# Output stage of a cross-attention and expert kernel: gate bias on VectorE, one-pass ranks, another order of splits, another home for the first rows

## The chip, the cores and the metric

The kernel runs on one core of a Trainium2 chip. The metric is the time of one execution in microseconds (us) on the device. TensorE is PE in the profile (its weight loads are PEld), VectorE is DVE, ScalarE is ACT, GpSimd is POOL and SyncE is SP; SP only starts DMAs.

## What is computed

```python
x = x + xattn(layernorm(x), ctx, Wq, Wk, Wv, Wo)   # x: 32 x 56 x 512, ctx: 32 x 1500 x 512
n = layernorm(x)
logits = n @ W_gate + b_gate                        # 8 experts
_, top_idx = top_k(logits, 2)
y_all = relu(einsum('bsd,edh->bseh', n, W_e) + b_e)
x = x + take_along_axis(y_all, top_idx).mean(experts)
```

Attention has 16 heads of 96 that share 4 key and value heads; its keys are the 1500 context rows and the 56 rows of x of the same batch entry. Its output, 1536 wide, is multiplied by Wo to 512.

## The kernel before, in words

There are 32 x 56 = 1792 rows of x. Every large product is made from numbers cut in two parts (hi and lo): hi is the value rounded to the format that PE reads in one pass (fp32r), lo is the rest, and three products hi x hi, hi x lo, lo x hi are added. A plain fp32 product takes PE two passes, an fp32r product one.

The kernel has four stages, each a block in which every engine has its own program. A block ends when all engines are through, and only then do the engines go on.

1. `project` makes queries, keys and values of x.
2. `attend` loops over the 32 batch entries: keys and values of the context (L802, L815), scores, softmax, weighted values (L858 to L883).
3. `combine`, the output stage, works in `OT` = 14 tiles of 128 rows. For tile t: `output` (L1218) makes 36 products of 128x512 of the attended rows with Wo; `norm` (L1121, VectorE) adds x and normalises; `turn` (L1195) transposes the normed rows on PE; `logits` (L1203) makes the gate's scores, four products with the gate weights and one with the bias row; `gate` (L1142, VectorE) picks the two experts; `rank` (L1211) counts on PE, by a triangular matrix `upper` and by the running count `cum`, how many rows went to each expert before; `put` (L1158, VectorE) makes places of that; `scatter` (L1063, POOL) writes the row numbers there by an indirect DMA. PE and VectorE have an order written out by hand: the small products of earlier tiles stand among the 36 of the current one. In `output(t)` they are `logits(t-2)` after the tenth product, `turn(t-1)` near the end and `rank(t-2)` right behind it. The last tile takes two gates.
4. `experts` gathers the rows of each expert in 35 tiles of 128, multiplies (L1493), scatters the results and adds them.

At the end of `attend` POOL splits Wo in six pieces (`split_wo`, lines 143, 146 and 147: one cast and two subtractions) and then the attended rows of tile 0 (L646, L648). These rows come from device memory by `load_rows` (L211) into the home of the pieces, so SP loads them after the sixth split (L603). In `combine` SP's queue loads the rows of tile 1, x, the row sums and the attended rows of the last batch entry, the gate weights and bias, and the expert bias `be` (L997); then it starts, tile by tile, the loads of attended rows, x, expert weights (`load_expert`) and the stores of the tile's results (`store_rows`, L986 and L988). The normed rows have one buffer: VectorE writes it (L1140) only when the store of the tile before has landed. VectorE and ScalarE split the expert bias (L1101, L1173) ahead of the first `norm`. POOL makes constants (L1034 to L1046), normalises the last batch entry, and then alternates between `scatter(t)` and `split_expert`, which cuts 1280 of an expert's 2048 columns per partition in two parts.

Of the kernel before, what the change touches and what calls it, by code (L numbers as in the profile page):

```python
# [23 lines left out]
F32 = mybir.dt.float32  # L24
# [76 lines left out]
EARLY_W, LATE_W = 2 * D + D // 2, D // 2 + D  # L101
LATE_RING, LO_PIECES = 4, 4
# [384 lines left out]
def attend(nc, w, stream, io, scratch):  # L487


    with ExitStack() as ctx:  # L490
# [19 lines left out]
        home = [pr[0:HD, n:n + 2, :].rearrange("p n c -> p (n c)") for n in (2, 0)]  # L510
        pproj = [ctx.enter_context(nc.psum_tensor(f"ps_proj{i}", [P, 512], F32)) for i in range(2)]
# [21 lines left out]
        with nc.Block() as block:  # L533
            @block.sync
            def _(sp):
# [60 lines left out]
                bring_back(B - 2)  # L596
                load_wo(sp, stream, io, RAW)
# [3 lines left out]
                store(B - 1, 1)  # L601

                sp.wait_ge(stream["lo"], (B + 1) * LOADS)  # L603
                sp.wait_ge(att_stored, START + (B - 1) * 16)
                load_rows(sp, scratch, 0, stream["first"], first_loaded)
                for h in range(2, KV):
                    store(B - 1, h)

            @block.gpsimd
            def _(pool):  # L610
# [30 lines left out]
                for n in range(LOADS):  # L641
                    split_wo(pool, stream, n)

                (hi, lo), raw = stream["first_parts"], stream["first"]
                pool.wait_ge(first_loaded, 16)
                pool.tensor_scalar(hi, raw, 1.0, 0.0, ALU.mult, ALU.add).then_inc(stream["first_hi"], 1)  # L646
                pool.wait_ge(stream["first_hi"], 1)
                pool.tensor_tensor(lo, raw, f(hi), ALU.subtract).then_inc(stream["first_lo"], 1)  # L648
# [262 lines left out]
def combine(nc, stream, early, io, scratch):  # L911

    with ExitStack() as ctx:
# [3 lines left out]
        bg = sb("b_gate", [1, E])  # L917
        ident, allones = early["ident"], early["allones"]
        upper = sb("upper", [P, P])
# [9 lines left out]
        att = [stream["first"], sb("att", [P, HT, P])[:]]  # L929
        ats = [[home, sb(f"att_{n}", [P, HT, P], F32R)[:]] for home, n in zip(stream["first_parts"], ("hi", "lo"))]  # L930
        home = [sb(f"last_{n}", [HD, H * Q])[:] for n in ("attended", "inverse")]
        x = sb("x_rows", [P, 2, D])
        stats, mv, std, rstd = sb("stats_g", [P, 6]), sb("mv_g", [P, 2]), sb("std_g", [P, 1]), sb("rstd_g", [P, 1])
# [5 lines left out]
        sels, tot = early["selected"], sb("selected_sum", [P, E])  # L939
# [29 lines left out]
        with nc.Block() as block:  # L969
            @block.sync  # L970
            def _(sp):
# [24 lines left out]
                sp.dma_start(bg[:], io["bg"]).then_inc(small_loaded, 16)  # L996
                sp.dma_start(be_raw, io["be"]).then_inc(b_loaded, 16)  # L997
                load_x(1)
# [4 lines left out]
                for t in range(OT):  # L1003
# [12 lines left out]
                    if t < E:  # L1016
                        load_expert(t)
# [14 lines left out]
            def _(pool):  # L1032
                for ap, value in ((eps, EPS), (ident, 0.0), (allones, 1.0), (upper, 0.0), (cum, 0.0)):
                    pool.memset(ap[:], value).then_inc(consts, 1)  # L1034
                for ap, step in zip(counts, (1, CAP)):
                    pool.iota(ap[:], pattern=[[step, E]], base=0, channel_multiplier=0).then_inc(consts, 1)
                pool.iota(counts[2][:], pattern=[[P, OT], [ROWS, 2]], base=0, channel_multiplier=1).then_inc(consts, 1)
                pool.iota(empty_i, pattern=[[1, P]], base=2 * ROWS, channel_multiplier=P).then_inc(consts, 1)
                pool.wait_ge(consts, 9)
# [3 lines left out]
                pool.affine_select(out=upper[:], in_=upper[:], compare_op=ALU.is_ge, fill=1.0, base=0,  # L1043
                                   pattern=[[-1, P]], channel_multiplier=1).then_inc(consts, 1)
                for dst, src in zip((iota, base, ids), counts):
                    pool.tensor_copy(dst[:], src[:]).then_inc(consts, 1)  # L1046
# [23 lines left out]
                for e in range(2):  # L1070
                    split_expert(e)
                pool.wait_ge(cleared, 16)
                pool.wait_ge(consts, 15)
                for t in range(OT):
                    scatter(t)
                    if t + 2 < E:
                        split_expert(t + 2)

            @block.scalar
            def _(act):  # L1080
# [21 lines left out]
                act.wait_ge(consts, 15)  # L1102
# [11 lines left out]
            def _(dve):  # L1114
# [27 lines left out]
                def gate(t):  # L1142

                    dve.wait_ge(g_done, t + 1)
                    dve.tensor_copy(lg[:], pg[:]).then_inc(logits_ready, 1)
# [29 lines left out]
                for t in range(OT - 1):  # L1175
                    norm(t)
                    if t + 2 < OT:
                        split(t + 2)
                    if t > 1:
                        put(t - 2)  # L1180
# [436 lines left out]
```

## Time and profile before

| | |
|---|---|
| time, median of 3 runs | 3424.66 us (3420.46 to 3425.6) |
| the profiled execution | 3425.12 us, of which the span of the trace is 3423.4 |
| PE busy | 3324.6 us (97%) |
| PEld busy | 3095.0 us (90%) |
| DVE busy | 2038.8 us (60%) |
| ACT busy | 1645.3 us (48%) |
| POOL busy | 1025.0 us (30%) |
| mean granted PE clock | 0.985 of full speed |

A row of a timeline is: start, duration, engine, line of the kernel, operation, output<-inputs, shapes, count; in square brackets the idle time of the engine ahead of it and what ended it. Times count from the start of the span. A clock of 1.00 is 2.4 GHz, 0.50 is 1.2 GHz.

### The profile page before, as it was taken

The numbers are of one execution on the slowest core, as the hardware profiler recorded it, in microseconds if no ns is written. First come the engines' busy times: TensorE is split into PE (matmuls) and PEld (weight loads), VectorE is DVE, ScalarE is ACT, GpSimd is POOL, SyncE is SP. The second block draws the span as 40 slices with busy tenths as digits, with TensorE's granted clock in tenths as the row PEclk, the third lists the DMA queues.
The fourth block names the chain that finished last, engine by engine and source line by source line (L and its number), as shares of the span: only waits on it lengthen the run. The fifth ranks groups of instructions, "written<-read, shape, count | busy, mean of one in ns | idle before, by whom it ended". The sixth has DMA issues, their size and how long they took to land. (4 is left out here: it accounts for less than half of the span.)

```text
span 3423.4 us, 64146 instructions
## 1 busy us (share of the span) xinstructions
PE 3324.6 (97%) x21514; PEld 3095.0 (90%) x21514; DVE 2038.8 (60%) x3003; ACT 1645.3 (48%) x3145; POOL 1025.0 (30%) x838
## 2 busy tenths in 40 slices
PE   8999999999999999999999999999999999989785
PEld 8989999999999999999999999999999999988674
DVE  5346666666666666666666666666666666665444
ACT  3225555555555555555555555555555555542231
POOL 0042222333323333333333222222222233345252
PEclk9999999999999999999999999999999999999887
DMA  6542222222222212222222222222222222217466
GB/s 222 200 142 62 59 60 64 64 64 64 60 62 62 56 51 61 58 60 63 64 63 64 64 64 64 64 60 63 59 58 63 64 64 64 65 56 209 110 197 209
DMA packets 308535, 284.53 MB, mean 83 GB/s; under 512 B 200826, under 2 KB 257650, under 8 KB 308489
## 3 DMA queue, kind: packets, MB, share of 16 engines
q1 hardware_dynamic: 301961, 265.56, 26.8%
q0 software_dynamic: 6528, 18.39, 1.6%
q8 instruction: 26, 0.43, 0.1%
q14 instruction: 20, 0.16, 0.0%
HBM read 208.31 MB, written 75.54 MB: 83 GB/s over the span
## 5 line engine op out<-in xcount | busy, mean ns | idle before, releaser
L815 PE MATMUL ps_proj<-wv_hi,parts 128*125 128x384 f32 x3072 | 875.6, 339 | 0.0
L760 DVE TENSOR_TENSOR probs_lo<-probs,probs_hi 125x448 fp32r<-125x448 f32 (+1 forms) x896 | 680.6, 776 | 275.7 <-ACT probs_hi L687 263.3
L802 PE MATMUL ps_proj<-parts,wk_hi 128*128 128x500 f32 x2304 | 709.8, 389 | 2.9 <-DVEq L715 2.9
L815 PEld LDWEIGHTS ps_proj<-wv_hi,parts 128*125 128x125 f32 x3072 | 559.9, 185 | 5.8
L143 POOL TENSOR_SCALAR parts<-raw 128x1000 fp32r<-128x1000 f32 (+1 forms) x198 | 239.5, 1210 | 958.1 <-PE ps_proj L815 776.7
L679 ACT ACTIVATE probs<-ps_scores 125x448 f32<-125x448 f32 (+1 forms) x896 | 462.9, 517 | 121.2 <-PE ps_scores L863 78.3
L815 PE MATMUL ps_proj<-wv_lo,parts 128*125 128x384 f32 x1536 | 518.4, 338 | 0.0
L802 PEld LDWEIGHTS ps_proj<-parts,wk_hi 128*128 128x128 f32 x2304 | 430.6, 188 | 91.0 <-DVEq L715 3.2
L687 ACT CAST probs_hi<-probs 125x448 fp32r<-125x448 f32 (+1 forms) x896 | 484.1, 540 | 28.3
L666 ACT CAST values_hi<-ps_proj 125x384 fp32r<-125x384 f32 x384 | 184.4, 480 | 645.4 <-PE ps_proj L815 645.4
L729 DVE TENSOR_TENSOR values_lo<-ps_proj,values_hi 125x384 fp32r<-125x384 f32 x384 | 214.1, 558 | 431.8 <-ACT values_hi L666 429.1
L863 PE MATMUL ps_scores<-queries_hi,keys_lo 104*125 104x224 f32 (+1 forms) x1664 | 454.6, 273 | 0.0
L858 PE MATMUL ps_scores<-queries_hi,keys_hi 96*125 96x224 f32 (+1 forms) x1664 | 452.1, 272 | 0.0
L859 PE MATMUL ps_scores<-queries_lo,keys_hi 96*125 96x224 f32 (+1 forms) x1664 | 451.8, 272 | 0.0
L881 PE MATMUL ps_attended<-probs_hi,values_hi 125*97 125x224 f32 x1664 | 447.5, 269 | 1.4 <-DVE probs_lo L760 1.2
L802 PE MATMUL ps_proj<-parts,wk_lo 128*128 128x500 f32 x1152 | 447.8, 389 | 0.0
L882 PE MATMUL ps_attended<-probs_hi,values_lo 125*96 125x224 f32 x1664 | 442.8, 266 | 0.0
L883 PE MATMUL ps_attended<-probs_lo,values_hi 125*97 125x224 f32 x1664 | 442.2, 266 | 0.0
L660 ACT CAST keys_hi<-ps_proj 96x500 fp32r<-96x500 f32 x288 | 165.0, 573 | 499.7 <-PE ps_proj L802 499.7
L198 POOL TENSOR_TENSOR probs<-probs 96x448 f32<-96x448 f32 x31 | 35.7, 1152 | 1209.1 <-DMA probs<-inverse_sums 1209.1
L720 DVE TENSOR_TENSOR keys_lo<-ps_proj,keys_hi 96x500 fp32r<-96x500 f32 x288 | 193.2, 671 | 336.0 <-ACT keys_hi L660 335.6
L863 PEld LDWEIGHTS ps_scores<-queries_hi,keys_lo 104*125 104x125 f32 (+1 forms) x1664 | 306.5, 184 | 2.3
(199 smaller groups left out, 5720.9 us busy)
## 6 DMA issues: line engine op xcount, KB each, us to landing
raw<-in_ctx SPq DMA_DIRECT2D x192, 500.0 KB, 3.6
qk_hi<-proj_out_hi SPq DMA_DIRECT2D x60, 224.0 KB, 2.0
qk_lo<-proj_out_lo SPq DMA_DIRECT2D x60, 224.0 KB, 2.3
queries_hi<-qk_hi SPq DMA_DIRECT2D x32, 336.0 KB, 3.5
queries_lo<-qk_lo SPq DMA_DIRECT2D x32, 336.0 KB, 3.6
att_raw<-attended SPq DMA_DIRECT2D x128, 84.0 KB
probs<-att_raw SPq DMA_DIRECT2D x31, 336.0 KB, 5.8
probs<-inverse_sums SPq DMA_DIRECT2D x31, 336.0 KB, 3.1
```

Of the source, the lines that this page charges most:

```text
L143: pool.tensor_scalar(hi, raw, 1.0, 0.0, ALU.mult, ALU.add).then_inc(stream["hi"], 1)
L679: act.activation(pr[0:R, u % PRING, 0:N], psc[0:R, u % SBANKS, 0:N], ACT.Exp, scale=SCALE).then_inc(exp_done, 1)
L687: act.copy(prs[0][0:R, u % PRING, 0:N], pr[0:R, u % PRING, 0:N]).then_inc(p_hi, 1)
L760: dve.tensor_tensor(prs[1][0:R, u % PRING, 0:N], pr[0:R, u % PRING, 0:N], f(prs[0][0:R, u % PRING, 0:N]), ALU.subtract).then_inc(p_lo, 1)
L802: mm = pe.matmul(pproj[n % 2][:, 0:CS], w["wk"][a][:, j // 3, i * P:(i + 1) * P], ct[v][:, c, j // 3, :], start=(j == 0), stop=(j == 3 * K ...
L815: mm = pe.matmul(pproj[n % 2][0:VT, 0:KD], ct[a][:, t // VTC, j // 3, s], w["wv"][v][:, j // 3, :], start=(j == 0), stop=(j == 3 * KT - 1))
L858: pe.matmul(o, kt[0][:, h, s], q[0][0:HD, c], start=True, stop=False)
L859: pe.matmul(o, kt[0][:, h, s], q[1][:, c], start=False, stop=False)
L863: mm = pe.matmul(o, kt[1][:, h, s], q[0][:, c], start=False, stop=True)
L881: pe.matmul(o, vt_hi[:, t, h], hi, start=(t == 0), stop=False)
L882: pe.matmul(pav[0:HD, h % 2, 0:GQ], vt_lo[:, t, h], hi, start=False, stop=False)
L883: mm = pe.matmul(o, vt_hi[:, t, h], lo, start=False, stop=(t == NVT))
```

## The change

- The rows of tile 0 are loaded over the home of the value weights' hi part, as soon as the last value projection is done, and POOL splits them after the third piece of Wo, the lo part in three subtractions. The sixth piece of Wo is split in `combine`, behind POOL's first constants; tile 0's products wait for the pieces one by one. The load of the expert bias moves behind that split.
- The gate bias is spread over 128 partitions by its DMA and added by VectorE when it takes the scores out of PSUM; the bias product is gone.
- `upper`, `allones`, `tot` and `cum` become fp32r, so each rank product takes one pass.
- In `output(t)` `rank(t-2)` now stands behind the seventh product, `turn(t-1)` behind the nineteenth, `logits(t-1)` behind the twenty-eighth. VectorE does `norm(t)`, `put(t-1)`, `split(t+2)`, `gate(t)`. So a gate runs one tile earlier than before, and the last tile has one.
- POOL splits an expert ahead of the scatter of tile t-1, for t in `EXPERT_AT`; the loads follow the same list.

```diff
 EARLY_W, LATE_W = 2 * D + D // 2, D // 2 + D
+EXPERT_AT = (0, 1, 3, 4, 6, 7, 9, 10)
...
         home = [pr[0:HD, n:n + 2, :].rearrange("p n c -> p (n c)") for n in (2, 0)]
+        first = f(w["wv"][0][:]).rearrange("p k c -> p (k c)").rearrange("p (k r) -> p k r", r=P)
...
                 bring_back(B - 2)
+
+                sp.wait_ge(proj_done, B * NPROJ)
+                sp.wait_ge(att_stored, START + (B - 1) * 16)
+                load_rows(sp, scratch, 0, first, first_loaded)
...
                     load_wo(sp, stream, io, n)
-                store(B - 1, 1)
-
-                sp.wait_ge(stream["lo"], (B + 1) * LOADS)
-                sp.wait_ge(att_stored, START + (B - 1) * 16)
-                load_rows(sp, scratch, 0, stream["first"], first_loaded)
-                for h in range(2, KV):
+                for h in range(1, KV):
...
                 pool.wait_ge(proj_done, B * NPROJ)
-                for n in range(LOADS):
+                for n in range(LOADS - 1):
                     split_wo(pool, stream, n)
-
-                (hi, lo), raw = stream["first_parts"], stream["first"]
-                pool.wait_ge(first_loaded, 16)
-                pool.tensor_scalar(hi, raw, 1.0, 0.0, ALU.mult, ALU.add).then_inc(stream["first_hi"], 1)
-                pool.wait_ge(stream["first_hi"], 1)
-                pool.tensor_tensor(lo, raw, f(hi), ALU.subtract).then_inc(stream["first_lo"], 1)
+                    if n == RAW - 1:
+                        (hi, lo), third = stream["first_parts"], HT // 3
+                        pool.wait_ge(first_loaded, 16)
+                        pool.tensor_scalar(hi, first, 1.0, 0.0, ALU.mult, ALU.add).then_inc(stream["first_hi"], 1)
+                        pool.wait_ge(stream["first_hi"], 1)
+                        for i in range(3):
+                            k = slice(i * third, (i + 1) * third)
+                            op = pool.tensor_tensor(lo[:, k], first[:, k], f(hi[:, k]), ALU.subtract)
+                        op.then_inc(stream["first_lo"], 1)
...
         wg = sb("w_gate", [P, KT, E])
-        bg = sb("b_gate", [1, E])
+        bg = sb("b_gate", [P, E])
         ident, allones = early["ident"], early["allones"]
-        upper = sb("upper", [P, P])
+        upper = sb("upper", [P, P], F32R)
...
-        att = [stream["first"], sb("att", [P, HT, P])[:]]
+        att = [stream["rows"], sb("att", [P, HT, P])[:]]
...
         x = sb("x_rows", [P, 2, D])
+        upper_f = x1[:, 1, 0:P]
...
         topf = sb("top_index_f", [P, E])
-        sels, tot = early["selected"], sb("selected_sum", [P, E])
+        sels, tot = early["selected"], sb("selected_sum", [P, E], F32R)
...
                 sp.dma_start(wg[:], io["wg"]).then_inc(small_loaded, 16)
-                sp.dma_start(bg[:], io["bg"]).then_inc(small_loaded, 16)
+                sp.dma_start(bg[:], io["bg"].broadcast_to([P, E])).then_inc(small_loaded, 16)
+                load_x(1)
+                sp.wait_ge(stream["lo"], (B + 1) * LOADS)
                 sp.dma_start(be_raw, io["be"]).then_inc(b_loaded, 16)
-                load_x(1)
...
                         sp.dma_start(f(be[E:2 * E, :]), be_lo).then_inc(b_moved, 16)
-                    if t < E:
-                        load_expert(t)
+                    if t in EXPERT_AT:
+                        load_expert(EXPERT_AT.index(t))
...
             def _(pool):
-                for ap, value in ((eps, EPS), (ident, 0.0), (allones, 1.0), (upper, 0.0), (cum, 0.0)):
-                    pool.memset(ap[:], value).then_inc(consts, 1)
+                for ap, value in ((eps, EPS), (ident, 0.0), (allones, 1.0), (upper_f, 0.0), (cum, 0.0)):
+                    pool.memset(ap[:].bitcast(F32), value).then_inc(consts, 1)
...
                 pool.iota(empty_i, pattern=[[1, P]], base=2 * ROWS, channel_multiplier=P).then_inc(consts, 1)
+                split_wo(pool, stream, LOADS - 1)
...
                                    pattern=[[-1, P]], channel_multiplier=1).then_inc(consts, 1)
-                pool.affine_select(out=upper[:], in_=upper[:], compare_op=ALU.is_ge, fill=1.0, base=0,
+                pool.affine_select(out=upper_f, in_=upper_f, compare_op=ALU.is_ge, fill=1.0, base=0,
                                    pattern=[[-1, P]], channel_multiplier=1).then_inc(consts, 1)
+                pool.wait_ge(consts, 12)
+                pool.tensor_copy(upper[:], upper_f).then_inc(consts, 1)
...
-                for e in range(2):
-                    split_expert(e)
                 pool.wait_ge(cleared, 16)
-                pool.wait_ge(consts, 15)
-                for t in range(OT):
-                    scatter(t)
-                    if t + 2 < E:
-                        split_expert(t + 2)
+                pool.wait_ge(consts, 16)
+                for t in range(OT + 1):
+                    if t in EXPERT_AT:
+                        split_expert(EXPERT_AT.index(t))
+                    if t > 0:
+                        scatter(t - 1)
...
                 act.copy(be[0:E, :], be_raw).then_inc(b_hi, 1)
-                act.wait_ge(consts, 15)
+                act.wait_ge(consts, 16)
...
                     dve.wait_ge(g_done, t + 1)
-                    dve.tensor_copy(lg[:], pg[:]).then_inc(logits_ready, 1)
+                    dve.tensor_tensor(lg[:], pg[:], bg[:], ALU.add).then_inc(logits_ready, 1)
...
                     dve.tensor_copy(pos[:, t, :], spots[:, t, :]).then_inc(placed, 1)
-                    dve.tensor_tensor(cum[:], cum[:], tot[:], ALU.add).then_inc(cum_ready, 1)
+                    dve.tensor_tensor(cum[:], f(cum[:]), f(tot[:]), ALU.add).then_inc(cum_ready, 1)
...
                 dve.tensor_tensor(be_lo.bitcast(F32R), be_raw, f(be[0:E, :]), ALU.subtract).then_inc(b_lo, 1)
-                dve.wait_ge(consts, 15)
-                for t in range(OT - 1):
+                dve.wait_ge(consts, 16)
+                dve.wait_ge(small_loaded, 32)
+                for t in range(OT):
                     norm(t)
+                    if t > 0:
+                        put(t - 1)
...
                         split(t + 2)
-                    if t > 1:
-                        put(t - 2)
-                    if t > 0:
-                        gate(t - 1)
-                put(OT - 3)
-                gate(OT - 2)
-                norm(OT - 1)
-                put(OT - 2)
-                gate(OT - 1)
+                    gate(t)
...
                     for k in range(KT):
-                        pe.matmul(pg[:], xt[:, k, :], wg[:, k, :], start=(k == 0), stop=False)
-                    pe.matmul(pg[:], allones[0:1, :], bg[:], start=False, stop=True).then_inc(g_done, 1)
+                        mm = pe.matmul(pg[:], xt[:, k, :], wg[:, k, :], start=(k == 0), stop=(k == KT - 1))
+                    mm.then_inc(g_done, 1)
...
                     n = 3 * HT
-                    last = t == OT - 1
                     for j in range(n):
+                        if t == 0 and j % (3 * WOT) == 0:
+                            pe.wait_ge(stream["lo"], B * LOADS + j // (3 * WOT) + 1)
...
                                        start=(j == 0), stop=(j == n - 1))
-                        if t > 1 and j == n // 4:
-                            logits(t - 2)
-                        if t > 0 and j == (n - 14 if last else n - 6):
+                        if t > 1 and j == n // 6:
+                            rank(t - 2)
+                        if t > 0 and j == n // 2:
                             turn(t - 1)
-                        if t > 1 and j == n - 6:
-                            rank(t - 2)
-                            if last:
-                                logits(t - 1)
+                        if t > 0 and j == 3 * n // 4:
+                            logits(t - 1)
...
-                pe.wait_ge(stream["lo"], (B + 1) * LOADS)
...
                 output(0, stream["first_parts"])
-                pe.wait_ge(consts, 15)
+                pe.wait_ge(consts, 16)
...
                 pe.wait_ge(table, 10)
-                pe.matmul(prow, row[:], allones[0:1, 0:1], start=True, stop=True).then_inc(row_turned, 1)
+                pe.matmul(prow, row[:], f(allones[0:1, 0:1]), start=True, stop=True).then_inc(row_turned, 1)
...
         stream = {
-            "raw_full": raw, "first": raw[:].rearrange("p n c -> p (n c)")[:, 0:HH].rearrange("p (k r) -> p k r", r=P),
+            "raw_full": raw, "rows": raw[:].rearrange("p n c -> p (n c)")[:, 0:HH].rearrange("p (k r) -> p k r", r=P),
...
             "be": sb("be", [2 * E, D], F32R), "b_moved": sem("be_moved"),
-            "ident": sb("ident_g", [P, P]), "allones": sb("all_ones", [P, P]),
-            "ids": sb("token_ids_f", [P, 2 * OT]), "pos": sb("places", [P, OT, 2], U32), "cum": sb("cumulated", [P, E]),
+            "ident": sb("ident_g", [P, P]), "allones": sb("all_ones", [P, P], F32R),
+            "ids": sb("token_ids_f", [P, 2 * OT]), "pos": sb("places", [P, OT, 2], U32), "cum": sb("cumulated", [P, E], F32R),
...
```

## Rows read from the trace of the kernel before

**Rows 1.** Windows by stage: tiles 0 to 2, 3, 4 to 12, and 13
```profile
core 0: us, PE busy (x) PEld busy (x) DVE busy (x) ACT busy (x) POOL busy (x), PEclk, DMA share, GB/s
3070.90:3105.10 34.20, 30.88 (x130) 25.32 (x131) 13.77 (x23) 8.11 (x9) 13.86 (x24) 0.90 0.80 245
3105.10:3117.30 12.20, 12.20 (x56) 10.05 (x55) 5.95 (x19) 2.24 (x3) 4.70 (x5) 0.86 0.54 183
3117.30:3212.00 94.70, 94.70 (x488) 79.76 (x487) 55.15 (x171) 20.20 (x27) 42.94 (x46) 1.00 0.70 170
3212.00:3224.10 12.10, 12.04 (x65) 9.92 (x63) 6.05 (x30) 0.88 (x2) 3.15 (x4) 1.00 0.52 174
```

**Rows 2.** Timeline of POOL, from the first split of Wo to the constants
```profile
3030.76 1.06 POOL L143 TENSOR_SCALAR parts<-raw 128x1024 fp32r<-128x1024 f32 x1 [39.10 <-PE ps_proj L815]
...
3033.40 1.68 POOL L147 TENSOR_TENSOR parts<-raw,parts 128x512 fp32r<-128x512 f32 x1
...
3065.19 1.47 POOL L646 TENSOR_SCALAR wk_hi<-raw 128x1536 fp32r<-128x1536 f32 x1 [4.90 <-DMA raw<-att_t]
3066.75 3.42 POOL L648 TENSOR_TENSOR wk_lo<-raw,wk_hi 128x1536 fp32r<-128x1536 f32 x1
3070.48 0.10 POOL L1034 MEMSET eps_g<- 128x1 f32 x1 [0.31 <-POOLq L533]
...
3071.65 0.29 POOL L1040 CAST empty_places<-x 120x128 f32<-120x128 int32 x1
```

**Rows 3.** Timeline of SP's queue, four of its issues around the opening
```profile
2991.69 0.35 SPq L205 DMA_DIRECT2D att_t<-probs  x1
...
3062.76 0.28 SPq L558 DMA_DIRECT2D row_sums<-attended  x1
...
3073.46 0.28 SPq L997 DMA_DIRECT2D raw<-in_be  x1
...
3088.51 0.72 SPq L988 DMA_DIRECT2D xn_rows<-xn_g  x1
```

**Rows 4.** Timeline of PE, its first product and its wait in tile 2
```profile
3070.97 1.19 PE L1223 MATMUL ps_o<-parts,wk_hi 128*128 128x512 f32 x2 [8.97 <-PEq L533]
...
3101.95 0.38 PE L1214 MATMUL ps_rank<-selected_sum,upper 128*128 128x8 f32 x1 [3.25 <-DVE selected_sum L1156]
```

**Rows 5.** Timeline of ACT, the cast of the expert bias
```profile
3078.09 0.62 ACT L1101 CAST be<-raw 8x512 fp32r<-8x512 f32 x1 [1.32 <-DMA raw<-in_be]
```

**Rows 6.** Timeline of DVE, norm of tile 0 and end of tile 1's
```profile
3081.12 0.69 DVE L1128 TENSOR_TENSOR x<-ps_o,x_rows 128x512 f32<-128x512 f32 x1 [1.70 <-PE ps_o L1223]
...
3084.78 0.55 DVE L1140 TENSOR_SCALAR xn_g<-x,mv_g,rstd_g 128x512 f32<-128x512 f32 x1
...
3095.97 0.55 DVE L1140 TENSOR_SCALAR xn_g<-x,mv_g,rstd_g 128x512 f32<-128x512 f32 x1 [3.81 <-DMA xn_rows<-xn_g]
```

**Rows 7.** Timeline of PE, turn and rank of tile 3, gate in tile 4
```profile
3115.22 0.60 PE L1200 MATMUL ps_t<-ident_g,xn_g 128*128 128x128 f32 x4
3115.65 0.29 PE L1214 MATMUL ps_rank<-selected_sum,upper 128*128 128x8 f32 x2
...
3116.02 0.48 PE L1223 MATMUL ps_o<-parts,att_hi 128*128 128x512 f32 x1
...
3116.57 0.64 PE L1223 MATMUL ps_o<-parts,att_hi 128*128 128x512 f32 x2
...
3117.27 0.62 PE L1223 MATMUL ps_o<-parts,wk_hi 128*128 128x512 f32 x2
...
3119.54 0.96 PE L1208 MATMUL ps_g<-w_gate,xt_g 128*128 128x8 f32 x8
3120.43 0.38 PE L1209 MATMUL ps_g<-b_gate,all_ones 1*128 1x8 f32 x2
3120.74 0.50 PE L1223 MATMUL ps_o<-parts,wk_hi 128*128 128x512 f32 x1
```

**Rows 8.** Timeline of PE after the last product
```profile
3230.84 0.59 PE L1209 MATMUL ps_g<-b_gate,all_ones 1*128 1x8 f32 x2
3233.19 0.60 PE L1214 MATMUL ps_rank<-selected_sum,upper 128*128 128x8 f32 x2 [1.76 <-DVE selected_sum L1156]
```

## The prediction

> **What bounds the kernel now.** I read the windows by stage first, then the timelines of POOL, SP and PE around the places where PE stands still. Up to 3062 us PE is full with attention, which the change leaves alone. The output stage runs from 3070.9 to 3224.1 and PE sets its pace: in tiles 4 to 12 it is busy for all of 94.70 us, at full clock [rows 1]. What lies around that is waiting. PE stands still for 8.97 us until the block opens, and 3.25 us in tile 2, where the rank waits for the selection [rows 4]; the mean clock is 0.90 in tiles 0 to 2 and 0.86 in tile 3, so part of each ran at 1.2 GHz instead of 2.4 GHz [rows 1]. After the last product a serial chain remains (norm, turn, gate, rank, places, scatter) [rows 8].
>
> Why the block opens late: POOL's six splits of the output weights fill 3030.76 to 3060.29 (the next row's start less its 4.90 idle), then it waits for the first rows, splits them (1.47 + 3.42), and opens the block 0.31 later, at 3070.48 [rows 2]. SP's last store of attention was issued at 3062.76 and took 0.28 [rows 3]: without the first rows everybody but POOL is done at 3063.04.
>
> **First rows, and five splits instead of six.** The load can go at 3030.76, when the last value projection ends: the attended rows of the batch before were sent off at 2991.69 [rows 3], 39 us earlier. It is one DMA moved ahead of `load_wo(RAW)` and three stores on SP, issued at a time when SP waits anyway. POOL then has 5 x 4.92 (the mean of six: 29.53 / 6) = 24.6 plus the first rows. Alone these took 1.47 + 3.42 = 4.9; beside VectorE's subtractions a third of them takes up to 1.68 [rows 2], so 2.2 + 3 x 1.68 = 7.3 at most (1.47 x 1.5 for the cast, an estimate). POOL ends at 3030.76 + 29.5 to 31.9 = 3060.3 to 3062.7, under SP's 3063.04. So SP opens the block, at 3063.04 + 0.31 = 3063.35: **-7.1 us**. The Trainium skill (SBUF — State Buffer, Who interferes with whom) says that a VectorE instruction with two SBUF inputs and a GpSimd instruction that reads SBUF exclude each other for a whole instruction. By that rule the upper figure holds, and were VectorE to win each time, the boundary would be POOL's again; that is a rival below.
>
> **The sixth split and tile 0.** It runs after nine constants (1.17 us [rows 2]), so it is ready by 3063.35 + 1.2 + 4.9 = 3069.4. PE starts 0.49 after the opening [rows 2, 4], at 3063.84, and needs that piece only after 30 products. Three products take 0.70 [rows 7], 0.23 each: 3070.8. No wait. All 36 are done at 3072.1 (at half clock in the beginning, as before, 1.6 later).
>
> **Tiles 1 and 2.** The bias rows `be` are now loaded behind the sixth split; VectorE and ScalarE both wait for them before tile 0's norm. From issue to ScalarE's cast took 4.63, the cast 0.62 [rows 3, 5], VectorE's part about as much (estimate). That gives norm 0 a start between 3072.1 (the product) and 3069.4 + 4.6 + 1.3 = 3075.3; I take 3074.2, as the queue is emptier than it was. Norm 0 lasts 4.21 (3081.12 to 3085.33 [rows 6]): 3078.4. PE reaches the turn of tile 0 after 19 products, at 3076.5: **a new stall of 1.9**. Turn 0.43 and gate 0.89 [rows 7], 17 products 3.9, refills 0.2: tile 1 ends at 3083.8.
> Tile 2: seven products, the rank, twelve products: PE stands at the turn of tile 1 at 3088.4. VectorE writes those rows only when the store of tile 0's has landed: issued 18.03 after the opening, 7.46 later in use [rows 2, 3, 6]. SP's queue keeps its order there but for `be`, which I charge with 0.5: 3063.35 + 18.5 + 7.46 + 0.55 = 3089.9, **a stall of 1.5**. With 5.4 behind it tile 3 starts at 3095.3 instead of 3105.1. So -9.8 up to here: 7.1 from the boundary, 2.7 since two stalls of 3.4 replace 3.25 of waiting and most of the slow clock.
>
> **Tiles 3 to 13.** A tile now takes 94.70 / 9 = 10.52 [rows 1]. The bias on VectorE takes two passes off PE, 3120.43 to 3120.74 = 0.31; the add replaces a copy of the same 128x8 and costs nothing. The rank's four passes take 0.37 (3115.65 to 3116.02) [rows 7]; half of them saves 0.18, but as the rank no longer follows the turn, one more refill is paid, 0.09 (the two products after 3116.02 take 0.55 instead of 0.46): -0.09. I find 10.1. Tile 3, 12.2 at a mean clock of 0.86, comes to 10.1 too: -2.1. Tiles 4 to 12: 9 x 0.42 = -3.8. Tile 13 takes 12.1 because it holds two gates [rows 1]; with one, -2.0.
> Split and load of the experts move to later tiles; POOL was idle there and its last scatter, which ends the stage, keeps its place. But a split can now lie beside VectorE's gate. The rank asks for the gate 16 products (3.7) after PE's part of it ends, and the gate takes 1.76 [rows 8]; less 0.3 of handover the margin is 1.6. I allow +1.2 in all (bounds 0, and 6 x 0.6).
>
> **Tail.** The two bias passes at half clock, 0.59 [rows 8], and half of the rank's, 0.3: -0.9.
>
> **Sum.** -9.8 - 2.1 - 3.8 - 2.0 + 1.2 - 0.9 = -17.4. The profiled execution took 3425.12 (span 3423.4), 0.46 above the median shown: 3425.1 - 17.4 - 0.5 = **3407.3**. What a measurement of this kernel can tell from no change is about 0.2%, 6.8 us.
>
> **Rivals.**
> A, the clock falls at the new stalls. For: after 3.25 us of standing it was at half speed, and tile 3 lost 12.2 - 10.5 = 1.7 to it [rows 1, 4]. Against: the new stalls are half as long. Two or three times 1.7: 3410.7 to 3412.4. The Trainium skill (TensorE: Matmul & The Clock Gate, A second HAM failure mode) tells of a kernel whose small pauses between groups of products kept its clock swinging; by that, A would hold. Chance 0.18.
> B, no new stall and no overlap, if `be` and the store land sooner in an emptier queue: 3.4 + 1.2 better, 3402.7. Chance 0.10.
> C, POOL still opens the block, because its splits are held up by VectorE for longer. At most the first rows take twice 7.3: 3070.0, and the 7.1 shrink to nothing: 3411 to 3414.4. Against: six splits in the same company stayed at 4.92. Chance 0.08.
> D, slower: the rank, now at the seventh product, waits for the gate in every tile. Margin 1.6; the gain of 17.4 is gone once the gate is late by 1.45 beyond it in all 12 tiles, a gate of 4.8 instead of 1.76. Were each as late as tile 2's (3.25 and 1.7 of clock): 12 x 5 - 17 = +43, 3467. For: the selection was awaited once [rows 4]. Against: that came from the late norm, whose rows waited 3.81 for a store [rows 6]. Chance 0.04.
> E, nothing is won, as the experts' stage waits for something that doesn't move: 3424.7. Against: its start follows the last tile's scatter. Chance 0.05.
>
> **The numbers.** Forecast 0.55, so A, B and C make faster 0.91, E same 0.05, D slower 0.04. The range of 3401 to 3416 takes in the forecast with its bounds, B, A and C.
>
> **What would show it.** After: the block opening near 3063.4 with SP's store last; PE's first product half a us behind it; a wait of PE at the turn in tiles 1 and 2 with VectorE's normed rows as releaser, and none for the weights; 10.1 per tile from tile 4; no matmul of the gate bias; one gate in tile 13. Wrong would be a POOL split as the last thing before the opening, a clock under 1.00 in tiles 1 to 3, or idle time of PE ahead of the rank.

## The result, and the profile after

The changed kernel takes 3405.2 us (median of 4 runs, 3404.47 to 3410.28), the kernel before 3422.96 beside it (4 runs, 3420.46 to 3425.6): a ratio of 0.9952 [0.9938, 0.9967], 17.8 us faster. The forecast was 3407.3 and 17.4 us. The profiled execution of the changed kernel was the longest of its four (3410.28 us, span 3408.5), so its trace shows 14.9 us of gain. A second profiled execution of the same kernel (3407.27 us, span 3405.5; run after_again below) is set beside it where the two differ, and they differ in just the places where the forecast was off.

POOL's timeline answers to [rows 2]: the first split of Wo, the first rows split ahead of the last pieces of Wo, the opening, the sixth piece, and the first instruction of the next block.

```profile
3030.06 1.06 POOL L144 TENSOR_SCALAR parts<-raw 128x1024 fp32r<-128x1024 f32 x1 [39.31 <-PE ps_proj L819]
...
3043.95 2.69 POOL L647 TENSOR_SCALAR wk_hi<-wv_hi 128x1536 fp32r<-128x1536 f32 x1
3046.72 4.80 POOL L651 TENSOR_TENSOR wk_lo<-wv_hi,wk_hi 128x512 fp32r<-128x512 f32 x3
...
3059.98 1.66 POOL L148 TENSOR_TENSOR parts<-raw,parts 128x512 fp32r<-128x512 f32 x1
3064.03 0.10 POOL L1040 MEMSET eps_g<- 128x1 f32 x1 [2.40 <-POOLq L535]
...
3067.48 1.27 POOL L148 TENSOR_TENSOR parts<-raw,parts 128x512 fp32r<-128x512 f32 x1
...
3227.04 0.15 POOL L1350 MEMSET incl<- 128x64 f32 x1 [4.04 <-POOLq L974]
```

POOL is done at 3061.64 and then idles 2.40 until the block opens at 3064.03, 6.45 before the old opening. SP's queue, answering to [rows 3], shows who opens it: its last store ends at 3063.54.

```profile
3029.87 0.41 SPq L212 DMA_DIRECT2D wv_hi<-att_t  x1
...
3063.25 0.29 SPq L560 DMA_DIRECT2D row_sums<-attended  x1
...
3068.78 0.30 SPq L1004 DMA_DIRECT2D raw<-in_be  x1
...
3084.07 0.51 SPq L993 DMA_DIRECT2D xn_rows<-xn_g  x1
```

PE's timeline [rows 4, 7]: first product, turn of tile 0, gate, rank, and the two longest waits at later turns ahead of the last tile.

```profile
3064.52 1.19 PE L1227 MATMUL ps_o<-parts,wk_hi 128*128 128x512 f32 x2 [2.03 <-PEq L535]
...
3080.20 0.65 PE L1203 MATMUL ps_t<-ident_g,xn_g 128*128 128x128 f32 x4
...
3082.79 0.95 PE L1211 MATMUL ps_g<-w_gate,xt_g 128*128 128x8 f32 x8
3083.60 0.48 PE L1227 MATMUL ps_o<-parts,att_hi 128*128 128x512 f32 x1
...
3087.16 0.17 PE L1217 MATMUL ps_rank<-selected_sum,upper 128*128 128x8 f32 x1
3087.19 0.25 PE L1219 MATMUL ps_rank<-cumulated,all_ones 128*128 128x8 f32 x1
3087.30 0.48 PE L1227 MATMUL ps_o<-parts,wk_hi 128*128 128x512 f32 x1
...
3092.36 0.66 PE L1203 MATMUL ps_t<-ident_g,xn_g 128*128 128x128 f32 x4 [2.06 <-DVE xn_g L1148]
...
3133.77 0.66 PE L1203 MATMUL ps_t<-ident_g,xn_g 128*128 128x128 f32 x4 [1.21 <-DVE xn_g L1148]
```

The first product still starts 0.49 behind the opening. The turn of tile 0 waits for nothing that counts; the next turn waits 2.06, another 1.21. From the gate's first matmul to the next product it is now 0.81 (before 1.20 [rows 7]), and the two rank passes take 0.14 from the first to the next product (before 0.37).

The windows by stage [rows 1]: tiles 0, 1, 2, 3, then 4 to 12, and 13.

```profile
core 0: us, PE busy (x) PEld busy (x) DVE busy (x) ACT busy (x) POOL busy (x), PEclk, DMA share, GB/s
3064.50:3075.60 11.10, 11.08 (x37) 8.89 (x38) 2.93 (x3) 2.10 (x2) 5.60 (x16) 0.73 0.62 170
3075.60:3085.50 9.90, 9.87 (x49) 7.93 (x48) 5.31 (x14) 3.54 (x4) 2.25 (x2) 1.00 0.79 221
3085.50:3098.10 12.60, 10.54 (x53) 8.58 (x53) 6.43 (x17) 2.36 (x3) 9.29 (x9) 1.00 0.89 292
3098.10:3107.90 9.80, 9.65 (x49) 7.74 (x48) 7.21 (x22) 2.25 (x3) 6.61 (x6) 1.00 0.73 181
3107.90:3200.50 92.60, 90.17 (x452) 74.06 (x451) 62.10 (x171) 20.30 (x27) 55.39 (x48) 1.00 0.76 186
3200.50:3210.60 10.10, 10.10 (x53) 8.22 (x51) 4.48 (x21) 0.88 (x2) 1.92 (x2) 1.00 0.63 209
```

Tile 0 took 11.1 us at a mean clock of 0.73; the window of tile 2 is 12.6 long, and PE was idle for 2.06 of it; in tiles 4 to 12 PE is idle for 2.43 of 92.6. VectorE's timeline [rows 6] shows why: the norm of tile 0, the normed rows of tile 1 behind a store, and the gate of tile 1.

```profile
3075.94 0.69 DVE L1136 TENSOR_TENSOR x<-ps_o,x_rows 128x512 f32<-128x512 f32 x1 [0.83 <-PE ps_o L1227]
...
3091.76 0.55 DVE L1148 TENSOR_SCALAR xn_g<-x,mv_g,rstd_g 128x512 f32<-128x512 f32 x1 [3.73 <-DMA xn_rows<-xn_g]
...
3096.81 0.86 DVE L1159 CAST top_index_f<-top_index 128x8 f32<-128x8 uint32 x1
3097.71 1.63 DVE L1162 TENSOR_SCALAR selected<-iota_f,top_index_f 128x8 f32<-128x8 f32 x2
...
3099.49 0.69 DVE L1136 TENSOR_TENSOR x<-ps_o,x_rows 128x512 f32<-128x512 f32 x1
...
3133.17 0.55 DVE L1148 TENSOR_SCALAR xn_g<-x,mv_g,rstd_g 128x512 f32<-128x512 f32 x1 [2.12 <-DMA xn_rows<-xn_g]
```

The norm of tile 0 waited last for PE's product, not for the expert bias. The normed rows of tile 1 waited 3.73 for the store of tile 0's, issued at 3084.07 and landed 7.7 later. The cast and the two comparisons of the gate took 0.86 and 1.63, beside POOL's split of an expert.

Cut at the opening, at the norms of tiles 3, 12 and 13 and at the opening of the next block (3241.58 before), the gain is, in us:

| stretch | forecast | after | after_again |
|---|---|---|---|
| opening of the output stage | -7.1 | -6.45 | -5.27 |
| opening to the norm of tile 3 | -4.8 | -2.80 | -1.75 |
| tiles 4 to 12 | -2.6 | -2.12 | -5.64 |
| tile 13 | -2.0 | -2.19 | -2.19 |
| tail | -0.9 | -0.98 | -1.49 |
| sum | -17.4 | -14.5 | -16.3 |

Of the first row's -6.45 and -5.27, -0.70 and +0.16 lie ahead of POOL's first split of Wo (3030.76 before, 3030.06 in after, 3030.92 in after_again), where the change does nothing: the boundary itself gave -5.75 and -5.43.

The rest of each trace's gain lies in the experts' stage, which the change does not touch: its length was 181.8 before, 181.5 and 180.3 after.

### The profile page after: what moved, and what is told of

Read it like the earlier page. It is cut to its first block and busy times, and to the rows that moved or that the text cites. A ratio compares the mean times of both kernels' runs of the same rounds, so it can differ in the third digit from the quotient of the medians.

```text
span 3408.5 us, 64036 instructions
## 1 busy us (share of the span) xinstructions
PE 3314.8 (97%) x21457; PEld 3083.7 (90%) x21457; DVE 2048.1 (60%) x3003; ACT 1645.9 (48%) x3145; POOL 1037.8 (30%) x841
```

## The experiments

They came in three groups, each on one chip with its own runs of the kernel before: 3422.17 us beside first_only, order_only, two_xn and no_lo; 3424.8 beside order_plain, bias_only, keep_clock and four_splits; 3423.25 beside the last four.

**first_only**: the boundary alone (first rows over the value weights' home, five splits, the sixth behind the constants, `be` behind it), on the kernel before.
```diff
+                load_rows(sp, scratch, 0, first, first_loaded)
                 load_wo(sp, stream, io, RAW)
...
-                for n in range(LOADS):
+                for n in range(LOADS - 1):
```


> The kernel before with only the first rows' new home, the sixth piece of Wo split in the output stage and the expert bias loaded behind it; gate, ranks and order as before. Theory (the parts add): the block opens about 6 us earlier and the rest of the stage shifts with it, so 5 to 7 us off the kernel before, 3416 to 3418. Rival (what the boundary gives is lost again to the half clock in tile 0 and to the wait for the store of the normed rows): 2 to 3 us off, 3420 to 3421.

3416.27 us, 0.9983 [0.9974, 0.9992]: -5.9. The block opened at 3064.16, 6.3 earlier, but the rank in tile 2, in the old order, paid a part back:

```profile
3097.62 0.60 PE L1219 MATMUL ps_rank<-selected_sum,upper 128*128 128x8 f32 x2 [5.26 <-DVE selected_sum L1161]
```

That wait was 3.25 before [rows 4]. PE reached this rank 6.3 earlier (3092.36, before 3098.70), but VectorE finished the selection only 4.3 earlier, behind normed rows that had waited 4.72 for a store (before 3.81 [rows 6]): 2.0 of the gain went into the wait, and 0.9 came back in tile 3, which took 11.3 instead of 12.2.

**order_only**: the changed kernel with the old boundary.
```diff
-                load_rows(sp, scratch, 0, first, first_loaded)
...
-                for n in range(LOADS - 1):
+                for n in range(LOADS):
...
+                load_rows(sp, scratch, 0, stream["rows"], first_loaded)
```


> The changed kernel with the old boundary (first rows behind six splits, expert bias not behind a split). Theory (the parts add): the gate bias, the one-pass ranks and the new order give 11 to 13 us, 3410 to 3412; block opening as before. Rival (the order only works because the stage starts earlier): under 8 us, above 3415.

3409.28 us, 0.9964 [0.9951, 0.9978]: -12.9. The block opened at 3070.54 as before, and PE's only wait in tiles 0 to 12 was 1.03 at one rank. The two halves add to -18.8, the whole gave -17.8 and -17.1: they are nearly independent, and about two thirds of the gain come from the order, the bias and the rank.

**order_plain** and **bias_only** split that larger half: the kernel before with the new order alone, and with the bias on VectorE alone.
```diff
-                        if t > 1 and j == n // 4:
-                            logits(t - 2)
-                        if t > 0 and j == (n - 14 if last else n - 6):
+                        if t > 1 and j == n // 6:
+                            rank(t - 2)
+                        if t > 0 and j == n // 2:
                             turn(t - 1)
...
+                        if t > 0 and j == 3 * n // 4:
+                            logits(t - 1)
```


> The kernel before with only the new order of gate, turn, rank, places and expert splits; bias still on PE, ranks still fp32, old boundary. Theory (the order moves the wait of tile 2 away, spares the half clock behind it and the second gate of the last tile): tile 2's wait for the selection falls from 3.3 us to under 1.5, the last tile has one gate; 5 to 8 us off the kernel before. Rival (the order alone is worth nothing, the passes spared on PE make all of the 12.9 us of the order with bias and ranks): within 2 us of the kernel before.


```diff
-                    dve.tensor_copy(lg[:], pg[:]).then_inc(logits_ready, 1)
+                    dve.tensor_tensor(lg[:], pg[:], bg[:], ALU.add).then_inc(logits_ready, 1)
...
-                    pe.matmul(pg[:], allones[0:1, :], bg[:], start=False, stop=True).then_inc(g_done, 1)
```


> The kernel before with only the gate bias added by VectorE. Theory (0.31 us of PE per tile and 0.59 in the tail): 4 to 5 us off the kernel before. Rival (PE's products wait for something else, so that spared passes turn into waiting): under 2 us off.

order_plain: 3418.74 us, 0.9983 [0.9974, 0.9992], -6.1. Tile 2's wait for the selection is gone; PE waits 0.27 and 0.96 at two early turns instead. Its tiles 4 to 12 take 94.7 together, as before, so its gain lies in tiles 0 to 3 (3.5 less) and in tile 13 (1.3 less). bias_only: 3421.2 us, 0.9989 [0.998, 0.9998], -3.6, a little under what was expected. What is left of order_only, 12.9 - 6.1 - 3.6 = 3.2, would be the one-pass rank, which was not tried alone. PE's timeline of bias_only, a gate and one wait:

```profile
3121.14 0.96 PE L1209 MATMUL ps_g<-w_gate,xt_g 128*128 128x8 f32 x8
3121.95 0.48 PE L1224 MATMUL ps_o<-parts,wk_hi 128*128 128x512 f32 x1
...
3169.88 0.39 PE L1215 MATMUL ps_rank<-selected_sum,upper 128*128 128x8 f32 x2 [2.04 <-DVE selected_sum L1156]
```

and VectorE's, ahead of that wait:

```profile
3165.07 0.55 DVE L1140 TENSOR_SCALAR xn_g<-x,mv_g,rstd_g 128x512 f32<-128x512 f32 x1 [3.35 <-DMA xn_rows<-xn_g]
```

The gate is 0.81 long instead of 1.20. But in one tile the normed rows waited 3.35 for a store, the rank behind them 2.04, and five tiles' saving of 0.39 was gone.

**two_xn** and **two_xn_again**: the changed kernel with a second buffer for the normed rows, in a free part of the stream's home. The late loads of the experts wait for the last reader of it.
```diff
-        xn = sb("xn_g", [P, D])
+        xn = [stream["raw_full"][:].rearrange("p n c -> p (n c)")[:, 3 * D:4 * D], sb("xn_g", [P, D])[:]]
...
-                    if t > 0:
-                        dve.wait_ge(xn_stored, 16 * t)
+                    if t >= 2:
+                        dve.wait_ge(xn_stored[s], t // 2 * 16)
```


> The changed kernel with a second buffer for the normed rows, so that no norm waits for the store of the tile before. Theory (the waits of PE at the turns of tiles 1, 5 and 7 come from that store): these waits of 2.1, 1.2 and 0.6 us go, 3 to 4.5 us off the changed kernel, 3401 to 3402. Rival (the traffic or the gate is late next): 0 to 1.5 us off, with PE waiting for something else in the same tiles.

> The changed kernel with a second buffer for the normed rows, once more. Theory: the single buffer costs the changed kernel 3 to 4.5 us, all of it at turns that wait for a store. So 3 to 4.5 us under the changed kernel on the same chip. Rival, that the first figure (3.8) was a difference between chips or calls: under 2 us.

> The changed kernel once more, on the chip of the runs beside it, so that these can be set against it directly. 3404.5 to 3406.5, 17 to 20 us under the kernel before; it is the zero line of the other runs of this group.

two_xn: 3401.42 us (3400.09 to 3402.83), 0.994 [0.9926, 0.9954]. two_xn_again, beside after_again, 3403.89 (3400.84 to 3405.35), 0.9939 [0.9925, 0.9953], against 3406.17 (3404.86 to 3407.97), 0.9949 [0.9936, 0.9963], for the changed kernel itself. So the median falls by 2.3 in the direct comparison, under the 3 to 4.5 expected and above the rival's 2, and by 3.8 in the first; the intervals of the ratios overlap, so the size of the gain is open. What the second buffer removes is plain in two_xn's windows and VectorE's timeline:

```profile
3104.00:3203.00 99.00, 99.00 (x502) 82.71 (x500) 63.95 (x190) 21.16 (x29) 57.07 (x50) 1.00 0.77 184
```

```profile
3087.94 0.55 DVE L1151 TENSOR_SCALAR xn_g<-x,mv_g,rstd_g 128x512 f32<-128x512 f32 x1
```

The window holds tiles 4 to 13 and PE is busy for all of it; a tile takes 9.89 (norm of tile 3 at 3104.39, of tile 13 at 3203.33). The normed rows of tile 1 wait for no store. From the opening to the norm of tile 3 it is 41.7 (two_xn_again 42.3), in after 44.2 and in after_again 45.2; the steady tiles are no shorter than after_again's 9.90, so the gain lies in the first tiles. In two_xn_again the rank of tile 1 waited 0.80 for the selection, so the gate is next in line.

**no_lo**: the changed kernel with the lo parts of six experts filled with zeros instead of subtracted, so that six experts' products with their lo parts add nothing. It takes part of POOL's reading away from beside VectorE's gate.
```diff
-                        op = pool.tensor_tensor(lo[:, c], raw[:, c], f(hi[:, c]), ALU.subtract)
+                        if e < 2:
+                            op = pool.tensor_tensor(lo[:, c], raw[:, c], f(hi[:, c]), ALU.subtract)
+                        else:
+                            op = pool.memset(f(lo[:, c]), 0.0)
```


> The changed kernel with the lo parts of experts 2 to 7 set to zeros by POOL in place of the subtraction. Theory (POOL's subtractions hold VectorE up at the gate, but the margin covers it): VectorE's two selections fall from 0.9 to 1.6 back to 0.36 us, the time stays within 1 us of the changed kernel. Rival (the late gates set the pace of the tiles, 10.29 instead of 10.0): 2 to 2.5 us off, tiles 4 to 12 at 10.0.

3403.87 us, 0.9951 [0.9937, 0.9964], the ratio of the changed kernel itself (0.9952 and 0.9949). As expected, the gate's two comparisons fell to 0.36 to 0.43 us from tile 2 on. Tiles 4 to 13 took 10.03 each, between after's 10.26 and after_again's 9.90. The contention with the subtractions is real (below), but what it costs the kernel is less than these runs can tell. Late stores are still there with these quick gates; VectorE's timeline of no_lo, the normed rows of tile 11:

```profile
3189.19 0.55 DVE L1151 TENSOR_SCALAR xn_g<-x,mv_g,rstd_g 128x512 f32<-128x512 f32 x1 [2.25 <-DMA xn_rows<-xn_g]
```

**keep_clock** and **four_splits** ask what tile 0's half clock is worth: six filler products ahead of the boundary; or four pieces of Wo split in attention, and two behind the opening.
```diff
+                pe.wait_ge(proj_lo, START + B * NPROJ)
+                for n in range(FILL):
+                    pe.matmul(pproj[0][0:VT, 0:2 * GQ], kt[0][:, 0, 0:VT], q[0][0:HD, 0:2 * GQ], start=True, stop=True)
```


> The changed kernel with six idle products behind the last weighted values, which fill part of the time in which PE stands still before the output stage opens. Theory (tile 0's half clock lies beside VectorE's and SP's start of the stage: row sums, tile 1's split, bias rows, and the store that tile 1 waits for): tile 0's products take 8.4 instead of 11.1 us, but PE then waits at the turn of tile 0 or 1, and the time is 0 to 1 us better. Rival (the half clock is on the path): 2 to 3 us better.


```diff
-                for n in range(LOADS - 1):
+                for n in range(LOADS - 2):
...
-                split_wo(pool, stream, LOADS - 1)
+                for n in range(LOADS - 2, LOADS):
+                    split_wo(pool, stream, n)
```


> The changed kernel with four pieces of Wo split in attention and two in the output stage. Theory (POOL's subtractions hold up VectorE's in the last us of attention, and PE waits for them): the two or three waits of PE at the end of attention shrink from 1.6 us to about 1.1, the opening comes 0.3 to 0.8 us earlier, and the time improves by as much or stays. Rival (the fifth piece comes late for tile 0 and the constants behind it too): 0.5 to 2 us slower.

Both 3406.46 us (0.995 [0.9936, 0.9963] and 0.995 [0.9937, 0.9964]): no difference to the changed kernel. keep_clock did not do what it was made for. PE stood 0.81 instead of 2.03, but its first product took 1.19 all the same, the clock was back at 1.00 only from 3069 on, and tile 0 took 9.87, as in traces without the filler (below). four_splits is the telling one. PE's timeline:

```profile
3062.19 0.70 PE L1228 MATMUL ps_o<-parts,wk_hi 128*128 128x512 f32 x2 [2.03 <-PEq L535]
...
3071.65 0.74 PE L1228 MATMUL ps_o<-parts,wk_hi 128*128 128x512 f32 x2 [2.37 <-POOL parts L148]
...
3079.30 0.65 PE L1204 MATMUL ps_t<-ident_g,xn_g 128*128 128x128 f32 x4 [1.46 <-DVE xn_g L1149]
...
3091.24 0.66 PE L1204 MATMUL ps_t<-ident_g,xn_g 128*128 128x128 f32 x4 [1.84 <-DVE xn_g L1149]
```

The first product takes 0.70: full clock. The block opened at 3061.70 and tile 0 had 8.6 us of work instead of 11.1. So it was ahead of after by 2.3 at the opening (0.3 to 0.8 were expected) and 2.5 more in the work of tile 0, but at the norm of tile 3 by only 1.1 (3107.09 against 3108.22): the rest went into the three waits, 2.37 for the last piece of Wo, 1.46 and 1.84 at the two turns (after waited 2.06 at the second). This is the forecast's tile 0 at full clock, with the forecast's two stalls (1.9 and 1.5) and a wait for Wo that the forecast did not have.

**two_xn_clock** and **two_xn_four** repeat both edits on top of the second buffer.

> Two buffers for the normed rows, and six filler products at the end of attention, which cut PE's standing at the boundary from 2.03 to 0.81 us and its half-clock stretch from 6.7 to about 3.3. Theory (the slow clock of tile 0 costs the changed kernel nothing since the store sets the pace of the first tiles; with the second buffer that cover is gone): 1 to 2 us under the kernel with two buffers alone. Rival (tile 0's clock is not worth anything here, because the turn of tile 0 waits for the norm in either case): within 0.7 us of it.

> Two buffers for the normed rows, and four pieces of the output weights split in attention, two behind the opening. With one buffer this opened the block 1.5 us sooner and held tile 0 at full clock, but PE waited 2.4 for the last piece and 1.5 and 1.8 at the next two turns, and the time was that of the changed kernel. Theory: of the three waits the one at the second turn is the store's and goes with the second buffer, the other two stay: 0 to 2 us under the kernel with two buffers alone. Rival (the wait for the piece and for the expert bias swallow all of it): 0 to 2 us above it.

3402.69 us (3401.15 to 3405.07), 0.9941 [0.9927, 0.9954], and 3400.07 us (3399.39 to 3406.63), 0.9939 [0.9926, 0.9953]. two_xn_clock is within the spread of two_xn_again. This time the filler held the clock, and its PE timeline shows where the time went:

```profile
3064.34 0.70 PE L1234 MATMUL ps_o<-parts,wk_hi 128*128 128x512 f32 x2 [0.81 <-PEq L536]
...
3074.48 0.70 PE L1234 MATMUL ps_o<-parts,att_hi 128*128 128x512 f32 x2 [1.71 <-DVE att_lo L1134]
...
3080.22 0.65 PE L1210 MATMUL ps_t<-ident_g,raw 128*128 128x128 f32 x4 [1.06 <-DVE raw L1155]
```

Full clock in tile 0, then 1.71 of waiting for the rows of tile 1 to be split and 1.06 at the turn: what feeds the first tiles is not ready sooner, whatever PE does. In two_xn_four the waits at both turns are gone, not only that at the second as expected; PE waited 0.90 for the last piece of Wo and 1.72 ahead of tile 1, behind POOL's constants. It has the lowest median of all, but its runs spread over 7 us, and against two_xn its interval tells nothing apart. The three kernels with two buffers lie 19 to 23 us under the kernel before and some 2 to 6 under the changed one; their order is open.

## Why the prediction was right, and where it was not

**What bounds the kernel: right.** PE sets the pace of the steady tiles, and the boundary and the early waits were the rest. The halves measured alone (first_only, order_only) give the forecast's two groups of terms, 7.1 and 10.3, as 5.9 and 12.9. That the forecast gain came within 0.4 us of the measured 17.8 and 17.1 is partly luck: the boundary and the first tiles gave less than forecast, the steady tiles of after_again 3.0 more.

**First rows and five splits: right mechanism, 1.4 too much.** SP opens the block. The first rows took 2.69 + 4.80 = 7.5 (alone 4.9 before), a little over the upper bound of 7.3, and it did not matter for the opening as POOL was 2.4 early. The Trainium skill (SBUF — State Buffer, Who interferes with whom) says that a VectorE instruction with two SBUF inputs contends with a GpSimd instruction that reads SBUF; the 7.5 against 4.9 agrees. But the forecast left the end of attention where it was, and the contention works both ways.

Count from POOL's first split, which the last value projection releases. The forecast opens the block 32.6 behind it. It opened 33.94 to 34.29 behind it in six traces with the new boundary (after, after_again, first_only, two_xn, two_xn_again, no_lo), and 39.71 to 39.87 behind it in four with the old one (before, order_only, order_plain, bias_only): 5.8 apart in the mean, not 7.1. In after the 1.4 are these: PE's last product of attention ended 32.43 behind the first split (before 31.24), 1.2 later, and from the end of SP's last store to the opening it took 0.49, where the forecast had 0.31. The longer POOL splits beside VectorE, the later attention ends: POOL was done 26.95 behind its first split in four_splits, 29.53 before and 31.58 in after, and PE's last product ended at 30.16, 31.24 and 32.43. PE's waits for VectorE's lo parts of the probabilities near the end go the same way: none in four_splits, 0.40 and 0.76 before, 0.28, 0.76 and 0.52 in after.

**The sixth split: right.** It was ready at 3068.75 (forecast 3069.4), and PE did not wait for it.

**Tile 0: this step failed.** The forecast's sum has the 36 products done at 3072.1, 8.3 behind the first; the 1.6 more that it names in brackets for the half clock went into no term. In after they were done at 3075.6: the clock was at half up to 3070.4, which cost 2.8 (11.05 from the first product to tile 1's). That is a long case, shared with two_xn (11.00); after_again took 10.02, and first_only, two_xn_again, no_lo and keep_clock 9.86 or 9.87, so the half clock usually cost 1.6 to 1.8, the size in the brackets. In after it also removed the stall that was expected behind it: `be` was split by 3075.1, inside the forecast's 3072.1 to 3075.3, so the norm waited for the product instead, and the stall of 1.9 at the turn of tile 0 is not there (0.70 in after_again). The two errors partly cancelled, and four_splits shows them apart.

**The stall at the turn of tile 1: right, mis-sized.** 2.06 and 2.30 instead of 1.5, for the reason given: the one buffer and a store that lands 7.7 after its issue. Its store was issued 20.0 behind the opening, where the forecast had 18.5. two_xn removes the stall.

**Tiles 3 to 13: two terms mis-sized.** The undisturbed tile is 9.90, not 10.1. The bias passes save 0.39 and not 0.31, the rank 0.23 and not 0.09: 10.52 - 0.62 = 9.90. The refill that was charged to the rank is there (the product behind it takes 0.32 instead of 0.23), but order_plain, which sets rank and turn apart with the old passes, has steady tiles no longer than before's: taken together it costs nothing. Over nine tiles the 0.2 is 1.8 more gain.

The allowance of 1.2 for slow gates was put at the rank; in after three ranks came late for the selection, by 0.31, 0.05 and 0.27 (tiles 3, 9 and 11). In its place PE waited at the turns of tiles 5, 7 and 10, for 1.21, 0.62 and 0.50. The first two are the store's: VectorE waited 2.12 each time for a store that landed 10.6 and 11.7 after its issue, where the median is 7.6. Ahead of the third the normed rows took 1.53 instead of 0.55, beside POOL's cast of an expert. That slow gates make these stores late is not shown: in no_lo, with quick gates, VectorE waited 1.81 and 2.25 for stores that landed 11.2 and 11.6 after their issue, and why they land late stays open. Tiles 6, 8, 9 and 11 of after took 11.30, 10.67, 10.11 and 11.05, from first product to first product; its other steady tiles, and all of after_again's, 9.83 to 9.98. These four tiles are the 3.5 that after_again gained more here: 2.43 of it is idle PE, and the rest lies beside these waits and the late ranks, where PE counts as busy.

**Tile 13 and the tail: right**, -2.0 against -2.19, and -0.9 against -0.98 and -1.49.

**The rivals.** A, the clock falling at the new stalls, held in one execution of two. In after the waits of 2.06 and 1.21 left the clock at 1.00. In after_again, PE's timeline and its windows:

```profile
3093.46 1.11 PE L1203 MATMUL ps_t<-ident_g,xn_g 128*128 128x128 f32 x4 [2.30 <-DVE xn_g L1148]
```

```profile
3091.00:3093.00 2.00, 0.16 (x1) 0.00 (x0) 0.14 (x1) 1.42 (x1) 0.96 (x2) 1.00 1.01 402
3093.00:3095.00 2.00, 1.54 (x6) 1.45 (x7) 1.90 (x7) 0.39 (x1) 0.50 (x1) 0.59 1.14 326
3095.00:3097.00 2.00, 2.00 (x6) 1.58 (x6) 0.83 (x1) 0.19 (x1) 1.95 (x1) 0.56 1.08 340
3097.00:3099.00 2.00, 2.00 (x15) 1.78 (x14) 0.32 (x2) 0.00 (x0) 1.97 (x3) 1.00 0.14 47
```

A wait of 2.30, then 0.59 and 0.56 for four microseconds, at most 1.7 lost (0.41 x 2 + 0.44 x 2), which is the price that A had for one stall. A's time, 3410.7 or more, was reached by neither median. The Trainium skill (TensorE: Matmul & The Clock Gate, A second HAM failure mode) speaks of small pauses that make the clock swing; the traces agree for this one pause and not for the rest, as from tile 4 on the clock stayed at 1.00 through waits of 1.21. B (no stall, 3402.7) did not occur in the changed kernel; two_xn, which takes the store's wait away, came to 3401.4 and 3403.9. C and D are out: POOL was 2.4 early, and no rank ahead of the tail was more than 0.31 late. E is out: the next block opened 14.5 and 16.3 earlier.

## What to carry to other kernels

When a steady loop bound by PE gets shorter, look next at what has one buffer: a wait of 1.81 for a store cost PE 0.2 in before's tiles of 10.5, and waits of 2.12 cost it 1.21 and 0.62 in after's, which take 9.9 undisturbed. A faster start is worth less than its size while the operations that feed the second and third tile keep their own times (four_splits had gained 4.8 on after up to its waits and kept 1.1 of it), so sum the path of the norm and of the loads as well as PE's. And treat the clock at a stage boundary as a branch with two prices, each followed through to the next wait, not as a footnote to one.

## What the runs showed of the hardware

- Before the half clock of tile 0 in after PE had been waiting in pieces (0.28, 0.76, 0.52, then 2.03). In four_splits the same 2.03 came behind products without a pause: the clock stayed at 1.00 there, and through the 2.37 that followed. With the same edit and the same waits (0.27, 0.76, 0.52, 0.81) the clock fell in keep_clock and held in two_xn_clock.
- VectorE and POOL slow each other: the gate's two comparisons took 1.63 beside POOL's split of an expert and 0.36 in the last tiles, its cast 0.86 and 0.17. POOL's 128x512 subtraction took 1.52 to 2.37 in attention and 1.27 alone behind the opening. Attention ended the later, the longer POOL split beside it (30.16, 31.24 and 32.43 behind POOL's first split in four_splits, before and after).
- A time from the start of the span carries what happened earlier: in six traces with the same code up to there, the opening lay between 3062.67 and 3065.21, 2.5 us apart. POOL's first split lay 2.3 apart in the same traces, and from it to the opening they agree within 0.35. So price a boundary from the last release ahead of it.
